# Perceiver block on one core: maxima and sums turned on VectorE in 32x32 blocks, and self-attention run in one program with the cross stage

## The diff under test

- `v_mcol` and `v_den`: VectorE transposes the 128x512 tile in 32x32 blocks, reduces over 32 columns, gathers the four partition groups with four small copies, reduces again, and transposes a broadcast column back. TensorE's 16 transposes for a unit and ScalarE's copy `a_rec` are gone. The sum of a unit is now done in the score stage behind it, at k = 5; the doubling of the last context tile moves to k = 8 of the sum stage.
- Unit 1's first three loads are all issued at k = 9 of unit 0, in place of one each at 9, 10 and 11.
- Self-attention becomes functions called at the end of the cross block, tile by tile: the output product is made per 128 rows (`wo_tile`), and the norm, the transposes and the q, k, v products of one tile run between the output products of others. VectorE rotates q and k together, in 128x512 operations; GpSimd only makes the mask.
- The scores are computed as 64x64 blocks into accumulators that already hold the mask, put there by a product with the identity; the scale goes into the exponential. VectorE's masking step is gone, and the whole division is one 128x1024 operation. The probabilities are no longer laid out as 128x128 blocks with zeros, so that 8 transposes for a tile replace 16.
- ScalarE touches the Sqrt, Exp and Gelu functions ahead of their use.
- The loads of the feed-forward weights, of `bout` and of the self-attention weights wait for other events, as their places in memory have changed.

```diff
+        M["quads"] = mem.put("quads", [P, P // SQUARE + 1, HALF // SQUARE], F32, at=mem.offset["scores"] + 4 * (KT - 1) * HALF)
...
-    def v_mcol(dve, u, bank=MAX_ROWS):
+    def squares(t):
+        return t[:, :].rearrange("p (b n) -> p b n", n=SQUARE)
+
+    def quad(q):
+        return slice(SQUARE * q, SQUARE * (q + 1))
+
+    def v_mcol(dve, u, first=False, second=False):
+        blocks, side = squares(banks[MAX]), M["quads"][quad(QUADS - 1), :, :]
+        dve.wait_ge(s_mx, (KT - 1) * (u + 1))
+        if not first:
+            dve.wait_ge(s_sub, KT * u)
+        dve.transpose(banks[MAX][:, :], mx[:, :]).then_inc(s_mt, 1)
         dve.wait_ge(s_mt, u + 1)
-        dve.tensor_reduce(col[:, 0, :], banks[bank][:, :].rearrange("p (j n) -> p j n", j=4), AX.X, ALU.max).then_inc(s_mcol, 1)
-        dve.wait_ge(s_mcol, u + 1)
-        dve.tensor_copy(mx[:, :].rearrange("p (j n) -> p j n", j=4),
-                        col[:, 0, :].unsqueeze(2).to_broadcast([P, 4, P])).then_inc(s_mrep, 1)
+        if not first:
+            dve.wait_ge(s_mb, u)
+        if not (first or second):
+            dve.wait_ge(s_rec, u - 1)
+        dve.tensor_reduce(col[:, :], blocks, AX.X, ALU.max).then_inc(s_mcol, 1)
+        dve.wait_ge(s_mcol, (2 * QUADS + 1) * u + 1)
+        for q in range(QUADS):
+            dve.tensor_copy(side[:, q, :], col[quad(q), :]).then_inc(s_mcol, 1)
+        dve.wait_ge(s_mcol, (2 * QUADS + 1) * u + QUADS + 1)
+        for q in range(QUADS):
+            dve.tensor_reduce(col[quad(q), :], side[:, 0:QUADS, :].rearrange("p q b -> p b q"), AX.X,
+                              ALU.max).then_inc(s_mcol, 1)
+        dve.wait_ge(s_mcol, (2 * QUADS + 1) * (u + 1))
+        dve.transpose(blocks, col[:, :].unsqueeze(2).to_broadcast([P, HALF // SQUARE, SQUARE])).then_inc(s_mb, 1)
...
     def v_den(dve, u, first=False):
-        dve.wait_ge(s_dt, u + 1)
-        dve.tensor_reduce(col[:, 2, :], banks[SUM_ROWS][:, :].rearrange("p (j n) -> p j n", j=4), AX.X,
-                          ALU.add).then_inc(s_dcol, 1)
-        dve.wait_ge(s_dcol, 2 * u + 1)
-        dve.reciprocal(col[:, 3, :], col[:, 2, :]).then_inc(s_dcol, 1)
-        dve.wait_ge(s_dcol, 2 * u + 2)
+        blocks, side = squares(rec), M["quads"][quad(QUADS - 1), :, :]
+        dve.wait_ge(s_sum, (KT - 1) * (u + 1))
         if not first:
             dve.wait_ge(s_o, C * u)
-        dve.tensor_copy(rec[:, :].rearrange("p (j n) -> p j n", j=4),
-                        col[:, 3, :].unsqueeze(2).to_broadcast([P, 4, P])).then_inc(s_drep, 1)
+        dve.transpose(rec[:, :], acc[:, :]).then_inc(s_dt, 1)
+        dve.wait_ge(s_dt, u + 1)
+        dve.wait_ge(s_mb, u + 1)
+        dve.tensor_reduce(col[:, :], blocks, AX.X, ALU.add).then_inc(s_dcol, 1)
+        dve.wait_ge(s_dcol, (2 * QUADS + 2) * u + 1)
+        for q in range(QUADS):
+            dve.tensor_copy(side[:, q, :], col[quad(q), :]).then_inc(s_dcol, 1)
+        dve.wait_ge(s_dcol, (2 * QUADS + 2) * u + QUADS + 1)
+        dve.tensor_reduce(side[:, QUADS, :], side[:, 0:QUADS, :].rearrange("p q b -> p b q"), AX.X, ALU.add).then_inc(s_dcol, 1)
+        dve.wait_ge(s_dcol, (2 * QUADS + 2) * u + QUADS + 2)
+        for q in range(QUADS):
+            dve.reciprocal(col[quad(q), :], side[:, QUADS, :]).then_inc(s_dcol, 1)
+        dve.wait_ge(s_dcol, (2 * QUADS + 2) * (u + 1))
+        dve.transpose(blocks, col[:, :].unsqueeze(2).to_broadcast([P, HALF // SQUARE, SQUARE])).then_inc(s_rec, 1)
...
-    def t_max_rows(pe, u, bank=MAX_ROWS):
-        pe.wait_ge(s_mx, (KT - 1) * (u + 1))
-        for j in range(4):
-            ins = pe.transpose(banks[bank][:, j * P:(j + 1) * P], mx[:, j * P:(j + 1) * P], ident[:, :])
-        ins.then_inc(s_mt, 1)
-
-    def t_max_cols(pe, u, first=False):
-        pe.wait_ge(s_mrep, u + 1)
-        if not first:
-            pe.wait_ge(s_sub, KT * u)
-        for j in range(4):
-            ins = pe.transpose(banks[MAX_COLS][:, j * P:(j + 1) * P], mx[:, j * P:(j + 1) * P], ident[:, :])
-        ins.then_inc(s_mb, 1)
-
-    def t_den_rows(pe, u, last=False):
-        pe.wait_ge(s_sum, (KT - 1) * (u + 1))
-        pe.wait_ge(s_out, KT * (u + 1 if last else u + 2))
-        for j in range(4):
-            ins = pe.transpose(banks[SUM_ROWS][:, j * P:(j + 1) * P], acc[:, j * P:(j + 1) * P], ident[:, :])
-        ins.then_inc(s_dt, 1)
-
-    def t_den_cols(pe, u):
-        pe.wait_ge(s_drep, u + 1)
-        for j in range(4):
-            ins = pe.transpose(banks[SUM_COLS][:, j * P:(j + 1) * P], rec[:, j * P:(j + 1) * P], ident[:, :])
-        ins.then_inc(s_db, 1)
...
+        v_mcol(dve, v, second=first)
         for k in late[1:4]:
             v_plo(dve, 0, 0, k)
-        v_den(dve, u, first)
+        if first:
+            v_den(dve, u, first)
...
+            if k == 5:
+                v_den(dve, u - 1)
...
-            elif 9 <= k < 12:
-                load_rawt(act, 0, 1, (k - 8) % 3)
+            elif k == 9:
+                for i in (1, 2, 0):
+                    load_rawt(act, 0, 1, i)
...
+    def x_out(dve, link, t):
+        dve.wait_ge(s_y, t + 1)
+        if t == 0:
+            dve.wait_ge(s_yb, RT)
+            dve.wait_ge(s_st, 16 * UNITS)
+        link(dve.scalar_tensor_tensor(out=x1[:, t, :], in0=banks[4 + t], scalar=gate[:, 1:2], in1=xr[:, t, :],
+                                      op0=ALU.mult, op1=ALU.add))
+        link(dve.bn_stats(M["stats"][:, t, :], x1[:, t, :]))
...
+    def wo_tile(pe, t):
+        rows = slice(t * P, (t + 1) * P)
         for j in range(J):
-            pe.wait_ge(s_wo_lo, j + 1)
-            pe.wait_ge(s_at_lo, 2 * (j + 1))
-            if j < J - 2:
-                for t in range(RT):
-                    product(j, t)
-        for t in range(RT):
-            for j in (J - 2, J - 1):
-                ins = product(j, t)
-            ins.then_inc(s_y, 1)
+            if t == 0:
+                pe.wait_ge(s_wo_lo, j + 1)
+                pe.wait_ge(s_at_lo, 2 * (j + 1))
+            ins = split3(pe.matmul, banks[4 + t][:, :], at_hi[:, j, rows], at_lo[:, j, rows],
+                         wo_hi[:, j, :], wo_lo[:, j, :], j == 0, j == J - 1)
+        ins.then_inc(s_y, 1)
...
+        def normed(t):
+            x_out(dve, link, t)
+            norm_from_stats(dve, link, M, slice(t, t + 1))
+            dve.tensor_scalar(h[:, t, :], x1[:, t, :], M["mv"][:, t, 0:1], M["std"][:, 1, t:t + 1],
+                              ALU.subtract, ALU.mult).then_inc(s_h, 1)
+
+        def bias_and_rotate(t):
+            dve.wait_ge(s_flat, 3 * (t + 1))
+            if t == 0:
+                dve.wait_ge(M["s_sw"], 128)
+                dve.wait_ge(s_r, 16)
+            else:
+                dve.wait_ge(s_rot, 2 * t)
+            dve.tensor_tensor(qkv[:, t, :, :], flat[:, t % 2, :, :], bias[:, 0:3, :], ALU.add).then_inc(s_biased, 1)
+            dve.wait_ge(s_biased, t + 1)
+            pairs = qkv[:, t, 0:2, :].rearrange("p i (h f two) -> p (i h) f two", f=F, two=2)
+            turned = rot[:, t, :, :].rearrange("p i (h f two) -> p (i h) f two", f=F, two=2)
+            even, odd = pairs[:, :, :, 0], pairs[:, :, :, 1]
+            cos, sin = (rope[:, a, :].unsqueeze(1).to_broadcast([P, 2 * SNH, F]) for a in range(2))
+            for n, (a, b) in enumerate(((even, cos), (odd, sin), (even, sin), (odd, cos))):
+                dve.tensor_tensor(products[:, n, :, :], a, b, ALU.mult).then_inc(s_prod, 1)
+            dve.wait_ge(s_prod, 4 * (t + 1))
+            dve.tensor_tensor(turned[:, :, :, 0], products[:, 0, :, :], products[:, 1, :, :], ALU.subtract).then_inc(s_rot, 1)
+            dve.tensor_tensor(turned[:, :, :, 1], products[:, 2, :, :], products[:, 3, :, :], ALU.add).then_inc(s_rot, 1)
...
+        def shift(t):
+            s = t % 2
+            dve.wait_ge(s_sc, t + 1)
+            if t >= 2:
+                dve.wait_ge(s_p, t - 1)
+            link(dve.tensor_reduce(small[:, s, 0, :], sc[:, s, :, :], AX.X, ALU.max))
+            dve.tensor_tensor(att[:, s, :, :], sc[:, s, :, :], small[:, s, 0, :].unsqueeze(2).to_broadcast([P, SNH, SQ]),
+                              ALU.subtract).then_inc(s_sub, 1)
+
+        def divide(t):
+            s = t % 2
+            dve.wait_ge(s_exp, t + 1)
+            link(dve.tensor_reduce(small[:, s, 1, :], att[:, s, :, :], AX.X, ALU.add))
+            dve.reciprocal(small[:, s, 2, :], small[:, s, 1, :]).then_inc(s_inv, 1)
+            dve.wait_ge(s_inv, t + 1)
+            if t >= 2:
+                dve.wait_ge(s_pt, t - 1)
+            dve.tensor_tensor(pb[:, s, :, :], att[:, s, :, :], small[:, s, 2, :].unsqueeze(2).to_broadcast([P, SNH, SQ]),
+                              ALU.mult).then_inc(s_p, 1)
...
+        normed(0)
+        normed(1)
+        for t in range(RT):
+            bias_and_rotate(t)
+            if t + 2 < RT:
+                normed(t + 2)
+        shift(0)
+        shift(1)
+        for t in range(RT):
+            divide(t)
+            if t + 2 < RT:
```

(223 more changed lines are left out.)

456 lines of the change are left out of this document (158 added, 298 removed).

## The computation

```python
# cross-attention (float32)
xn = _layernorm(x, ln_gamma, ln_beta)
q = (xn @ w_q).reshape(B, SQ, NUM_HEADS, DIM_HEAD)
kv = context @ w_kv
...
scores = jnp.einsum('bqhd,bkhd->bhqk', q * SCALE, k)
attn = jax.nn.softmax(scores, axis=-1)
out = jnp.einsum('bhqk,bkhd->bqhd', attn, v).reshape(B, SQ, INNER)
out = out @ w_out + b_out
return out * jnp.tanh(gate[0])
# self-attention (bfloat16 products)
q = (xb @ Wq.astype(bf16) + bq.astype(bf16)).astype(jnp.float32)
...
q = apply_rope(q, cos, sin)
k = apply_rope(k, cos, sin)
att = jnp.einsum('bhqd,bhkd->bhqk', qb, kb) * (1.0 / np.sqrt(hd))
att = jnp.where(causal, att, -jnp.inf)
att = jax.nn.softmax(att, axis=-1)
y = jnp.einsum('bhqk,bhkd->bhqd', att.astype(bf16), vb).astype(jnp.float32)
# the whole
x = x + _L0_xattn_ref(_layernorm(x, axis=-1), ctx_1024, ...)
x = x + _L0_attn_ref(_layernorm(x, axis=-1), ...)
x = x + _L0_ffn_ref(_layernorm(x, axis=-1), ...)
```

## Where the time went without the edit

| what | us |
|---|---|
| median of three runs | 1460.29 |
| profiled execution / its span | 1462.11 / 1460.5 |
| TensorE busy, whole span | 1353.9 |
| TensorE busy, of the 1060 us from 190 to 1250 us | 1048.09 |
| VectorE busy in the same stretch | 739.34 |
| TensorE idle before score products, for VectorE's `ct_lo`, 60 to 190 us | 8.5 (5 times, longest 4.1) |
| first product with the output weights starts at | 1303.12 |
| TensorE's first transpose for self-attention starts at | 1332.90 |
| TensorE busy, of the 60 us from 1340 to 1400 us | 27.21 |
| VectorE busy in the same stretch | 52.59 |
| first feed-forward product starts at | 1419.50 |

### One profiled run, no edit

How to read it: one execution, slowest core, us unless ns; L and a number is a source line. 1 busy time by engine, 2 the same in 40 slices (tenths; PEclk the granted TensorE clock), 3 DMA queues, 4 the chain that set the end, 5 groups by cost and what they waited for, 6 DMA issues and landing times. The chain is left out here.

```text
span 1460.5 us, 20492 instructions
## 1 busy us (share of the span) xinstructions
PE 1353.9 (93%) x6242; PEld 1079.0 (74%) x6242; DVE 1028.4 (70%) x1382; ACT 734.8 (50%) x1248; POOL 632.7 (43%) x495
## 2 busy tenths in 40 slices
PE   4998979999999999999999999999999999987257
PEld 3776768888888888788888888888888887864233
DVE  6746895867576857786768676767776764686877
ACT  2735554554455444544654465445544552553544
POOL 2514753564355434643564346334733551243410
PEclk9999989999999999999999999999999999998558
DMA  5592324452444242423542353335333535674000
GB/s 201 162 336 89 95 66 130 137 163 58 134 141 149 75 127 94 155 73 121 159 134 82 118 164 117 102 102 180 99 108 102 179 105 202 238 215 123 1 1 29
DMA packets 117499, 184.95 MB, mean 127 GB/s; under 512 B 11416, under 2 KB 48792, under 8 KB 117424
## 3 DMA queue, kind: packets, MB, share of 16 engines
q1 hardware_dynamic: 107072, 159.75, 33.8%
q0 software_dynamic: 7040, 19.40, 5.4%
q10 hardware_dynamic: 3312, 4.98, 0.9%
HBM read 150.02 MB, written 36.70 MB: 128 GB/s over the span
## 5 line engine op out<-in xcount | busy, mean ns | idle before, releaser
L91 PE MATMUL psum<-aq_hi,ct_hi 128*128 128x512 f32 (+1 forms) x832 | 327.7, 394 | 17.2 <-DVE ct_lo L554 16.8
L92 PE MATMUL psum<-aq_lo,ct_hi 128*128 128x512 f32 (+1 forms) x832 | 325.8, 392 | 0.0
L93 PE MATMUL psum<-aq_hi,ct_lo 128*128 128x512 f32 (+1 forms) x832 | 325.8, 392 | 0.0
L634 POOL TENSOR_TENSOR acc<-scores,acc 128x512 f32<-128x512 f32 (+1 forms) x176 | 270.0, 1534 | 90.5 <-ACT scores L522 80.8
L91 PE MATMUL psum<-p_hi,nat_hi 128*128 128x512 f32 x768 | 304.2, 396 | 3.5 <-DVE ostage L619 3.5
L93 PE MATMUL psum<-p_hi,nat_lo 128*128 128x512 f32 x768 | 300.2, 391 | 0.0
L92 PE MATMUL psum<-p_lo,nat_hi 128*128 128x512 f32 x768 | 299.6, 390 | 0.0
L569 DVE TENSOR_TENSOR mx<-scores,mx 128x512 f32<-128x512 f32 (+1 forms) x176 | 144.2, 819 | 178.1 <-ACT scores L517 177.9
L517 ACT ACTIVATE scores<-psum 128x512 f32<-128x512 f32 (+1 forms) x208 | 124.2, 597 | 269.3 <-PE psum L93 268.5
L554 DVE TENSOR_TENSOR ct_lo<-rawt,ct_hi 128x512 fp32r<-128x512 f32 (+1 forms) x205 | 204.7, 999 | 42.1 <-ACT ct_hi L509 42.0
L589 DVE TENSOR_TENSOR p_lo<-scores,p_hi 128x512 fp32r<-128x512 f32 x192 | 183.5, 961 | 49.4 <-ACT p_hi L530 26.9
(11 more groups left out here) (203 smaller groups left out, 1491.3 us busy)
## 6 DMA issues: line engine op xcount, KB each, us to landing
rawt<-in_ctx_t SPq DMA_DIRECT2D x193, 256.0 KB, 3.1
nat_raw<-in_ctx SPq DMA_DIRECT2D x96, 256.0 KB, 3.4
ctx_sums<-ostage POOLq DMA_DIRECT2D x16, 1024.0 KB, 7.6
aq_raw<-in_L_ffn_w SPq DMA_DIRECT2D x64, 256.0 KB, 3.0
sums_raw<-ctx_sums SPq DMA_DIRECT2D x32, 512.0 KB, 9.3
absorbed_q<-stage SPq DMA_DIRECT2D x32, 448.0 KB, 6.8
aq_raw<-absorbed_q SPq DMA_DIRECT2D x56, 256.0 KB, 3.5
rawt<-in_ctx_t ACTq DMA_DIRECT2D x15, 256.0 KB, 4.8
```

Source lines behind the costliest of these rows:

```text
L91: mm(out, wh, xh, start=first, stop=False)
L92: mm(out, wh, xl, start=False, stop=False)
L93: return mm(out, wl, xh, start=False, stop=last)
L634: pool.tensor_tensor(acc[0:r, :], scores[0:r, half, k, :], before, ALU.add).then_inc(s_sum, 1)
```

## Expected

The prediction took TensorE to bound the units and VectorE self-attention. Its terms, 27 + 2 - 2 + 12 + 14 + 4 = 57 us faster, gave 1403 us, with a range of 1387 to 1421 us.

## On the chip

Change in run time: -0.26%.

The changed kernel took 1454.65 us (median) beside 1460.31 us for the kernel before: 0.9974 of its time, with a 95% interval of 0.9962 to 0.9986. The forecast was 1403 us.

The account below looks back on a forecast made before the run.

Parts of the forecast that it names:

- the forecast 57 us: Whole kernel: the predicted total gain, 27 + 2 - 2 + 12 + 14 + 4 us, giving 1403 us.
- the forecast's terms up to there: Units, before self-attention: 27 us from fewer transposes, 2 us from unit 1's earlier loads, 2 us lost to the sum.
- TensorE bounds the units, and 16 transposes a unit cost it 1.6 to 1.7 us: Units: TensorE busy 1048.09 of 1060 us; removing sixteen transposes of 1.6 us a unit gives about 27 us with restarts.
- Unit 1's earlier loads give 2 us: At unit 1: issuing its loads earlier takes about 2 of the 8.5 us waited there.
- VectorE's maximum takes 4 us and delays no subtraction: Units: the maximum takes an estimated 4 us; 5.3 us passed before the first subtraction, so subtractions start no later.
- The sum at k = 5 costs 2 us in all, as the ring of three tiles covers it: Score stages: a sum of some 4 us delays the next `ct_lo` tiles; the ring should cover it, 2 us allowed lost.
- 14 us up to the first softmax step: Before self-attention's softmax: norms, biases and rotations start under the output product; first shift at about 1350, not 1364 us.
- 12 us in the softmax: Self-attention's softmax: shorter without four masking steps (4.9 us) and waits for GpSimd (7.4 us).
- 4 us behind it: Behind the softmax: fewer transposes and earlier function tables save about 4 us.
- four waits of 1.85 us for GpSimd's half of a division: Self-attention's softmax: four divisions wait some 1.85 us each for GpSimd, 7.4 us that the change removes.

Follow-up runs that it names:

- The joined part alone: Changed kernel with TensorE's transposes put back and the bias of x behind the value products, keeping joined self-attention and unit 1's loads: 1442.83 us, ratio 0.9873.

## Looking back

### Why the time fell by 0.3% and not by 4%

**The main cause.** The forecast counted what leaves TensorE and what VectorE does in its place, and took the order of VectorE's other work as harmless. It wasn't: three pieces of VectorE's work stood ahead of what TensorE needed next. The doubling of the last context tile, moved from the start of the sum stage to its ninth tile (k = 8), made TensorE wait 22.8 us in 7 waits. The sum of a unit, put at k = 5 of the score stage, held up the next `ct_lo` tiles (the low parts of the context, which the scores need) and made five score stages up to 5.3 us longer. The bias of x, 2.7 us ahead of the last unit's scaling, made the value products take 58.2 us in place of 49.6. With the three set right, the kernel took 1416.1 us (0.9702 of the time before): 44 of the forecast 57 us were there, and 38.5 of them had been lost to the placement. The 13 us still missing are in self-attention: in the trace of that kernel the first output product came 29.3 us sooner than before the change, where the forecast's terms up to there come to 27, and from it to the end the kernel was 17.9 us shorter, where they come to 30.

**TensorE bounds the units, and 16 transposes a unit cost it 1.6 to 1.7 us: right, and a little more.** The sum stages that nothing disturbs went from 36.4 to 34.5 us, 1.9 us. With TensorE's transposes put back into the kernel whose bias was well placed, it took 0.9873 of the time before in place of 0.9702: 25 us, where the forecast was 27.

**Unit 1's earlier loads give 2 us: about right.** TensorE's waits for `ct_lo` between 60 us and the first sum stage went from 8.5 us in all to 5.5. No run tried the loads alone.

**VectorE's maximum takes 4 us and delays no subtraction: right.** Its operations took 4.05 us, the wait ahead of the subtractions fell from 5.3 to 4.2 us, and the sum took 4.4 us.

**The sum at k = 5 costs 2 us in all, as the ring of three tiles covers it: the step that failed.** The three buffers of `ct_lo` let VectorE be some way ahead of TensorE. In the first score stage of batch 4, 5.8 us lay from the end of one `ct_lo` to the start of the next, and a maximum with a `ct_lo` on either side. A tile takes TensorE 2.7 us, so three tiles cover 8.2 us; 4.4 us of sum and four operations of 0.7 us take 7.2 us. The margin of 1 us went to GpSimd: four of VectorE's operations near its own took 1.68 to 1.82 us in place of 0.69. The Trainium skill ("SBUF — State Buffer", Who interferes with whom) says that a VectorE instruction with two SBUF inputs contends with a GpSimd instruction that reads SBUF; the trace agrees for two `ct_lo` operations and a maximum that ran with GpSimd's `aq_lo` operations, as both sides read two SBUF tiles. The fourth, a maximum of 1.82 us, ran beside GpSimd's issue of a store and ended 0.4 us into an `aq_lo`; the same issue left operations of 0.69 us alone in other stages, and what held this one is not shown. Moving the sum to k = 10, where no `ct_lo` is left to make, brought 13.7 us by itself.

**The moved doubling of the last tile was in the change and in no term of the sum.** It takes 0.4 to 1.4 us and is due at k = 12; at k = 8 of VectorE's order it lay behind the moment of need in seven of the eight batches. Moving it back alone gave 10.6 us. In the first sum stage, where VectorE also has eleven splits of unit 0 to make, it cost 13.8 us of wait, but only 4 us of that came back when it was moved: VectorE is the bound there, and TensorE then waits for `ct_lo`. The same backlog took the 7 us by which the first sum stage had started sooner (2 us of them were there before the first score product): even with all three pieces set right that stretch is 4.5 us longer than before the change.

**The bias of x ahead of the value products was in no term either.** Late by 2.7 us, VectorE's splits came to run together with GpSimd's split of every fourth piece, three took 5.5 to 5.7 us four times in a row in place of 3.5 to 3.9, and the delay stayed for the whole stage. Put behind the value products it gave 7.6 us.

**A wait can cost more than itself.** Four score stages of the changed kernel have one wait of 2.3 to 2.4 us for a `ct_lo`. Behind three of them TensorE ran some 3 us at a granted clock of 0.50 (1.2 GHz), and those stages were 4.3 to 4.6 us longer than undisturbed ones; behind the fourth it stayed at 1.00, and the stage was 2.7 us longer. With the doubling put back the same four waits were there, and two were followed by the lower clock: their stages were 4.1 and 4.2 us longer, against 2.7 us for the other two. The lower clock is seen in the products' spacing, 0.43 us and then 0.23 us. The Trainium skill ("TensorE: Matmul & The Clock Gate", HAM oscillation) tells of a kernel in which each wait for data is followed by products at the lower clock; here waits shorter than those it tells of were enough, but not each time.

**Self-attention: the mechanism right, the terms too large.** Forecast: 14 us up to the first softmax step, 12 us in the softmax, 4 us behind it. Measured between the same moments: 10.4 us (61.2 to 50.8), 9.2 us (34.5 to 25.3), and a loss of 1.5 us (10.6 to 12.1) with 0.5 us won in the feed-forward layer. In the first, VectorE waited 1.4, 2.9 and 2.4 us for the q, k, v products of tiles 1 to 3. In the second, the forecast counted four waits of 1.85 us for GpSimd's half of a division; the trace before has two, and one more of 1.8 us at the end, from VectorE's last half to GpSimd's. In the third, the Sqrt table was loaded ahead of its use, but not for nothing. ScalarE in the changed kernel:

```profile
1392.49 1.28 ACT L1502 ACT_TABLE_LOAD   x1
1393.78 0.20 ACT L1502 ACTIVATE amax<-gmax 128x1 f32<-128x1 f32 x1
1393.89 1.00 ACT L1542 ACTIVATE p_t<-psum 128x1024 bf16<-128x1024 bf16 x1
1394.79 0.59 ACT L1556 ACTIVATE y_t<-psum 128x512 bf16<-128x512 bf16 x1
```

`p_t` and `y_t` stand behind the load, and TensorE's output product waits 3.66 us for that `y_t`. It then transposed the last probabilities at 1397.80 us, 1.6 us after they were done, so this can account for no more than that. Another 2.1 us lie at the end, where the last output tile is copied by 1406.21 us and VectorE first makes the feed-forward layer's norm and maximum of the tiles before it, until 1408.28 us; before the change this wait was 0.7 us. That these are where the 4 us went was read from the trace and not tried. The joined part alone, with unit 1's loads and the bias well placed, gave 1.3% of the time, 16 to 19 us.

**Why the sum hurt from batch 4 on.** In the first-half score stages of batches 2 and 3 GpSimd's store and `aq_lo` operations began 14.0 us into the stage, two of VectorE's operations were stretched, and the sum began at 18.8 us. From batch 4 on they began at 14.5 us or later, three were stretched, and the sum began 20.3 to 20.7 us into the stage; there TensorE waited. The shift of 0.5 us is in the trace before the change too. This is read from the traces, as no run held it fixed. Why the doubling was up to 4 us late in some batches and 0.3 us in another stays open.

### What to carry to other kernels

When work is moved from the bounding engine to one that is 70% busy, its share of the span says little: write down the receiving engine's order, and for every product of it the moment at which the bounding engine needs it. Put the new work where the next thing due is farthest (here the sum at k = 10 of the score stage, with no tile left to make, and not at k = 5), and leave small pieces that others wait for ahead of it. Price the margin with the stretched durations of the rows (1.8 us), not the undisturbed ones (0.7 us), and look at the granted clock behind a wait of the matrix engine, which can nearly double its cost.

### What the runs showed of the hardware that was not expected

- VectorE's transpose of 128x512 float32 in 32x32 blocks took 0.70 to 0.73 us, to PSUM as to SBUF, and from a column broadcast over 32 elements as well, which is near the 0.69 us of the maximum of two such tiles. Four copies of 32x16 took 0.77 us together undisturbed, but 1.76 to 3.70 us in the four places where GpSimd was making `aq_lo` or `nat_lo`.
- One wait of 2.3 to 2.4 us in an otherwise full stretch was enough, three times out of four in the changed kernel and two out of four with the doubling put back, for TensorE's granted clock to stand at 0.50 for some 3 us behind it.
